# Order of the weight and input loads in a fused recommendation head (pairwise products, two batch-normed layers) on one core

### Which function is being tuned?

```python
# B, N_FEAT, D = 2048, 32, 64;  HID1, HID2, HOF = 1024, 512, 64
def _batchnorm(h, g, beta):
    m = jnp.mean(h, axis=0); v = jnp.var(h, axis=0)
    return g * (h - m) * jax.lax.rsqrt(v + EPS) + beta
gram = jnp.einsum('bnd,bmd->bnm', x, x)
pairs = gram[:, _IU, _JU]                    # upper triangle, 496 pairs
flat = x.reshape(x.shape[0], -1)             # 2048 x 2048
h = _batchnorm(jax.nn.relu(flat @ W1 + b1), g1, beta1)
h = _batchnorm(jax.nn.relu(h @ W2 + b2), g2, beta2)
hof = h @ W3 + b3
return jnp.concatenate([hof, pairs], axis=1) @ Wc + bc
```

### What was edited?

In the SyncE queue, the second half of the first x tile (two quarters, 1 MB) goes behind all 16 first weight blocks; before, it was ahead of blocks 12 to 15. In the ScalarE queue, the other two quarters of it are issued after the split of weight block 8 instead of block 6. In pass 1, the SyncE queue's share of the next x tile (2 MB) goes ahead of weight blocks 14 and 15; before, it was behind them. What is loaded, and the order within each compute engine, stay.

```diff
+RELOAD_AT = KT - 2
...
             load_w1(0, 0)
             load_x(sp, 0, (0, 1), x_first, HALVES[0])
-            for k in range(1, HALF1_AT):
+            for k in range(1, KT):
                 load_w1(0, k)
             load_x(sp, 0, (0, 1), x_loaded, HALVES[1])
-            for k in range(HALF1_AT, KT):
-                load_w1(0, k)
...
             reload_x(sp, V_B, 0, (0, 1))
             sp.wait_ge(c_split, 2)
             for k in range(KT):
+                if k == RELOAD_AT:
+                    reload_x(sp, 1 + V_B, 1, (0, 1))
                 load_w1(1, k)
-            with sp.Fori(1, TILES) as n:
+            with sp.Fori(2, TILES) as n:
                 reload_x(sp, n + V_B, n, (0, 1))
...
             for k in range(KT):
                 hi_of_w1(0, k)
-                if k == TURNED_EARLY - 2:
+                if k == TURNED_EARLY:
                     load_x(act, 0, (2, 3), x_loaded, HALVES[1])
                 hi_of_x(0, k, True, slice(0, HB), first=True)
```

### What did one profiled run look like?

The page is one execution under the profiler, slowest core; times in us unless marked ns, Lnnn a source line. Parts: engine busy times, 40 slices in busy tenths (PEclk is TensorE's granted clock), DMA queues, the critical chain, the costliest instruction groups (busy, mean ns, idle before and its releaser), DMA issues. The chain is left out here.

```text
span 499.6 us, 7221 instructions
## 1 busy us (share of the span) xinstructions
PE 482.5 (97%) x2312; PEld 403.7 (81%) x2312; DVE 339.7 (68%) x587; ACT 158.1 (32%) x274; POOL 128.1 (26%) x104
## 2 busy tenths in 40 slices
PE   4989999999999999999998999999999999999995
PEld 4889988888888888888887888888888888888883
DVE  0886698579957996689976944752685564642576
ACT  1642241114111311253323212422423472342310
POOL 1780064333444434477980000000000000000000
PEclk9999999999999999999999999999999999999998
DMA  8999303920193009622891075059004000000000
GB/s 193 311 233 200 78 1 74 223 41 0 46 223 70 0 18 243 160 83 69 184 236 20 2 196 142 0 109 225 2 6 162 16 0 0 2 0 0 1 1 1
DMA packets 23986, 44.60 MB, mean 89 GB/s; under 512 B 2416, under 2 KB 2452, under 8 KB 23960
## 3 DMA queue, kind: packets, MB, share of 16 engines
q1 hardware_dynamic: 15448, 27.50, 23.3%
q10 hardware_dynamic: 8512, 16.78, 15.2%
HBM read 44.26 MB, written 0.01 MB: 89 GB/s over the span
## 5 line engine op out<-in xcount | busy, mean ns | idle before, releaser
L431 PE MATMUL ps<-x_hl,w_hl 128*128 128x512 f32 (+1 forms) x576 | 211.9, 368 | 3.6 <-issue 2.4
L433 PE MATMUL ps<-x_hl,w_hl 128*128 128x512 f32 (+1 forms) x576 | 211.4, 367 | 0.0
L432 PE MATMUL ps<-x_hl,w_hl 128*128 128x512 f32 (+1 forms) x576 | 210.4, 365 | 0.0
L431 PEld LDWEIGHTS ps<-x_hl,w_hl 128*128 128x128 f32 x576 | 108.5, 188 | 22.3 <-issue 2.7
L433 PEld LDWEIGHTS ps<-x_hl,w_hl 128*128 128x128 f32 x576 | 108.5, 188 | 18.4
L432 PEld LDWEIGHTS ps<-x_hl,w_hl 128*128 128x128 f32 x576 | 108.6, 189 | 18.1
L322 ACT CAST x_hl<-xT 128x512 fp32r<-128x512 f32 (+1 forms) x96 | 56.0, 585 | 164.1 <-PE ps L433 80.5
L585 DVE TENSOR_TENSOR x_hl<-xT,x_hl 128x512 fp32r<-128x512 f32 (+1 forms) x96 | 66.1, 691 | 51.2 <-ACT x_hl L322 49.3
L574 DVE STREAM_TRANSPOSE xT<-x_raw 128x512 f32<-128x512 f32 (+1 forms) x96 | 58.9, 646 | 21.7 <-DMA x_raw<-in_r_x_dram 21.6
L585 DVE TENSOR_TENSOR x_hl<-h,x_hl 128x512 fp32r<-128x512 f32 (+1 forms) x48 | 39.0, 819 | 34.9 <-ACT x_hl L322 34.7
L291 POOL TENSOR_TENSOR xT<-xT,x_hl 128x512 f32<-128x512 f32 x32 | 41.5, 1296 | 71.7 <-DVE x_hl L585 70.4
(11 more groups left out here) (83 smaller groups left out, 323.9 us busy)
## 6 DMA issues: line engine op xcount, KB each, us to landing
x_raw<-in_r_x_dram SPq DMA_DIRECT2D x12, 1024.0 KB, 11.3
x_raw<-in_r_x_dram ACTq DMA_DIRECT2D x12, 1024.0 KB, 14.6
h<-in_L_rec_W_dram SPq DMA_DIRECT2D x32, 256.0 KB, 11.5
x_raw<-in_r_x_dram ACTq DMA_DIRECT2D x8, 512.0 KB, 11.5
x_raw<-in_r_x_dram SPq DMA_DIRECT2D x8, 512.0 KB, 10.0
x_raw<-in_L_rec_W_dram SPq DMA_DIRECT2D x1, 2048.0 KB, 9.0
xT<-in_L_rec_W_dram SPq DMA_DIRECT2D x1, 128.0 KB, 2.1
xT<-in_L_rec_Wc_dram SPq DMA_DIRECT2D x1, 32.0 KB, 2.9
```

Of the source, the lines that this page charges most:

```text
L431: pe.matmul(acc, w_hi_ap, x_hi_ap, start=start, stop=False)
L432: pe.matmul(acc, w_hi_ap, x_lo_ap, start=False, stop=False)
L433: return pe.matmul(acc, w_lo_ap, x_hi_ap, start=False, stop=stop)
```

### How long did it take before?

| what | value |
|---|---|
| time, median of 3 runs (lowest, highest) | 498.95 us (498.14, 499.27) |
| the profiled execution: time, span | 501.38 us, 499.6 us |
| TensorE matmul busy | 482.5 us, 97% |
| VectorE, ScalarE, GpSimd busy | 339.7, 158.1, 128.1 us |
| TensorE idle: 0 to 12 us / 30 to 36 / 36 to 42 / 262 to 268 / 268 to 274 us | 6.81 / 1.43 / 0.97 / 0.58 / 0.84 us |
| moved by DMA, 18 to 24 / 24 to 30 / 30 to 36 us | 285 / 267 / 212 GB/s |
| moved by DMA, 238 to 244 / 244 to 250 / 250 to 256 / 256 to 262 us | 132 / 226 / 262 / 211 GB/s |
| the first tile's second half is issued: SyncE queue, ScalarE queue | 10.07 us, 18.89 us |
| the next x tile of pass 1 is issued: ScalarE queue, SyncE queue | 239.08 us, 249.69 us |
| its ScalarE part lands | about 254 us |
| weight blocks 14 and 15 of pass 1, split by ScalarE from | 253.75 us, 255.65 us |

### What was predicted before the run?

TensorE is busy for 97% of the span, so only its two gaps can move, with DMA saturated in both stretches. 1.8 us at the start plus 2.5 in pass 1 give 4.3 on 498.95, so 503.2 us, range 500.0 to 505.5.

### What happened to the run time?

New time over old: 1.0179, so slower.

The kernel became slower: 508.98 us median of six runs (506.59 to 510.50) against 499.2 us, a ratio of 1.0179 (95% interval 1.0150 to 1.0209), about 8.9 us.

The account below looks back on a forecast made before the run.

Parts of the forecast that it names:

- The late blocks hold TensorE at step 14 and make the next tile's turn late: Pass 1: step 14 waits for its split to 266.8, turn slips to about 269, pair product to about 271.3; 2.5 us.
- The clock stays: TensorE's clock in both stretches: taken as unchanged without being stated; the sum has no term for it.
- x lands sooner in pass 1: Pass 1: with x ahead of the last two weight blocks, x lands 2.3 us sooner, at 263.6.
- The second half of the first tile comes 1.5 us later or more, and costs 1.8 us: Start, before step 13: x behind the last weights comes at 36.2 or later, not 34.71; 1.8 us with ScalarE's later issue.
- DMA is saturated: Both stretches: queues serve transfers in order, so the change moves bytes about but does not end the transfers sooner.
- one mean rate, about 225 GB/s: Pass 1: the last two blocks' 0.5 MB costed at this rate, with blocks 14 and 15 landing at about 264.7 and 266.

### Why was the prediction wrong?

The change puts the second half of the first x tile behind all first weights, and in pass 1 puts 2 MB of the next x tile ahead of weight blocks 14 and 15. The prediction was slower by 4.3 us (503.2 us, range 500.0 to 505.5): 1.8 us at the start and 2.5 us in pass 1. The direction was right. The time was 508.98 us, 8.9 us slower by the ratio of 1.0179 (9.8 by the medians), and outside the range.

**The main cause** is the queue's order in pass 1. With only the reordering of pass 1 the kernel took 506.99 us, a ratio of 1.0174, so this part makes most of the loss. Block 14 stands behind 2 MB of x in SyncE's queue and is split by ScalarE at 262.22 us instead of 253.75. ScalarE's cast of x slice 14, VectorE's low part of it and a pair product stand one behind the other in in-order streams behind that split, so TensorE idles 5.43 us in step 12, two steps before the one that needs block 14 as weights. With the same loads, and ScalarE's splits of blocks 14 and 15 moved behind its casts of x slices 14 and 15, the kernel took 502.06 us and the ratio went from 1.0174 (1.0145 to 1.0204) to 1.0059 (1.0037 to 1.0081): 5.7 of 8.7 us hang on that one place in ScalarE's stream (4.9 of 7.7 by the medians), with the clock's share of it.

**Step by step.**

1. *The late blocks hold TensorE at step 14 and make the next tile's turn late: 2.5 us.* The prediction had the blocks late (264.7 us for block 14; it came at 262.2) and asked first when step 14 needs its weights, then what stands behind the low parts of x slices 14 and 15. It named VectorE's turn of the next tile and the product behind that, and passed over the products ahead of the turn. The product that step 12 waits for stands directly behind the low part of slice 14. This is the step that failed, and the dearest: the wait was 5.43 us in place of 1.42, 4.0 us more, and stood in step 12; in step 14 TensorE did not wait at all. The sum of this step is also short of its own rows: before, the matmul behind the product began 2.9 us behind the turn (265.96 to 268.84), which from a turn at 269 gives 271.9 and not 271.3.

2. *The clock stays.* The sum had no term for it. Behind the 5.43 us of idling the granted clock was 0.50 (1.2 GHz) until about 270 us, and the matmuls started 0.43 us apart instead of 0.23. Of the 5.95 us lost in this stretch of the profile, 4.0 are the longer wait and the other 1.9 fit the slow clock. The six runs had a mean clock of 0.987 to 0.991, where before had 0.997 in its profile. With 24 matmuls that fill the wait, on the reordering of pass 1 alone, the clock in the same stretch was 1.00 throughout, and from the end of the wait to the first relu it took 8.0 us instead of 9.6. The time was 505.29 us, where the unfilled kernel took 506.99; their intervals overlap.

3. *x lands sooner in pass 1.* That was right and worth nothing: x's last quarter was there at about 261.7 us instead of 265.9, 4.2 us sooner where 2.3 was forecast. The turn ran at 267.20 us without waiting for x, later than before (265.96), because it stood behind the low part of slice 15. The prediction had seen this, at about 269.

4. *The second half of the first tile comes 1.5 us later or more, and costs 1.8 us.* It came at 34.45 us against 34.71 before, and at 34.58 with the new start alone. The argument was that DMA is saturated, so whatever is last ends when the last did before, at 36.2. The new order ended sooner; why is not shown. Counted from the end of TensorE's first wait, four profiles with the new start (the second half behind all weights) had x 0.6 us later on the average than four with the old one (28.0 and 27.4 us), and the ranges overlap. With the start alone changed the kernel was 1.5 us slower (ratio 1.0031, interval 1.0001 to 1.0060), near the forecast 1.8 in size, but that is luck, since most of it is the clock. TensorE's wait ahead of step 13 was 2.2 us in all four profiles of the new start, and the clock fell to 0.50 behind it in two of them; with the old start the wait was 0.7 to 2.0 us and the clock never fell there. The two with the fallen clock were 1.7 us later at the next tile than the other two.

**What stays open.** The profiled execution of before was 2.2 us above its median, that of after 2.4 us below its own. So the two profiles differ by 5.2 us where the medians differ by 9.8. Of the six runs, the two with a mean clock of 0.991, the profiled one among them, took 506.6 and 507.0 us, and the four at 0.987 or 0.988 took 508.6 to 510.5. The profiled one kept its clock at the start; that the other four lost theirs there fits these numbers, but none of them was profiled. Nor is it known why the reordering of pass 1 alone costs 7.7 to 8.7 us in the medians and ratios and 5.2 us in its profile, between 60 us and the first relu of pass 1.

### What carries over to other kernels?

Before a small load is put behind a large one in a queue, look not for the instruction that uses its data but for everything that stands behind its first reader in that engine's stream, and behind those in the next engine's: here a weight block that step 14 uses stopped TensorE in step 12. If the load must be late, move its first reader behind the work that doesn't need it; that took the ratio from 1.017 to 1.006. And when a change makes one long wait of TensorE out of a short one, add a term for the clock: 5.4 us of idling cost about 1.9 us more. Behind waits of 2.2 us at the start of this kernel the clock fell in two profiles of four, so one profile does not tell what such a wait costs; the medians of many runs and the mean clock of each do.

### What was not expected of the hardware?

The rate of a saturated DMA differed with what was moved. While SyncE's queue moved only weight blocks (256 KB each, to all 128 partitions), it made 385 GB/s; while it moved only x quarters (32 partitions each, two of them side by side), 205 to 213. Both at a DMA share of 1.05 to 1.07 (a stretch and its length, the busy time of TensorE, weight load, VectorE, ScalarE and GpSimd, then TensorE's granted clock, DMA share, GB/s):

```profile
20.00:22.00 2.00, 2.00 (x19) 2.00 (x18) 2.00 (x4) 1.46 (x4) 2.00 (x3) 1.00 1.05 385
...
24.00:26.00 2.00, 2.00 (x19) 2.00 (x18) 2.00 (x4) 1.48 (x4) 2.00 (x2) 1.00 1.06 205
```

These are two stretches of the kernel after. The Trainium skill, page "SBUF — State Buffer", section "Door 1: The DMA port swizzle (why `[64,N]` ≈ `[32,N]`)", states that partitions 0 to 63 reach only 8 of the 16 ports, and 64 to 127 the other 8. SyncE's two quarters are partitions 0 to 63, and the ratio of 205 to 385 agrees with half the ports. No run changed the partitions of a load, so this is not shown to be the cause. The prediction costed all transfers at one mean rate, about 225 GB/s, and had block 14 land at 264.7 us, when it was there at 262.2; how much of that is the rate was not separated.

The other queue got no share at first: in the kernel before, ScalarE's part of x was issued at 18.89 us, and between 20 and 24 us only SyncE's queue moved data.

```profile
q1 hardware_dynamic: 270, 0.52, 108.1%
```

```profile
q1 hardware_dynamic: 221, 0.42, 107.6%
```

These are all the queues' rows of the kernel before for 20 to 22 us and for 22 to 24 us (packets, MB, share of the 16 engines); q1 is SyncE's queue, and from 24 us the two queues moved about half each.
